# Stores of a two-layer LoRA kernel: ScalarE issues its own blocks' transfers, and the last half block leaves as two sets of 64 partitions

## The chip, the cores and the metric

The kernel runs on one core of a Trainium2 chip. TensorE does the matrix products, ScalarE and VectorE copy and round, GpSimd prepares a few constants, and SyncE issues the transfers between HBM and SBUF. The metric is the device time of one execution in microseconds. Before the change it is 74.2 us, the median of three runs (73.95 to 74.34).

## What is computed

Both layers act on a batch of 32 sequences of 32 tokens with 512 features, float32. The first adds a dense product and a gated mixture of low-rank experts, the second adds a dense product and one low-rank product whose A matrix is chosen by the sequence:

```python
def _L0_cond_ref(x, language_ids, W, Wr, A, B):
    base = einsum('btd,od->bto', x, W)
    logits = einsum('btd,ed->bte', x, Wr) + 5.0 * one_hot(language_ids, 8)[:, None, :]
    topw, topi = top_k(logits, 2)
    gates = sum(one_hot(topi, 8) * softmax(topw)[..., None], axis=-2)
    h = einsum('btd,erd->bter', x, A)                       # 8 experts, rank 16
    return base + 2.0 * einsum('bter,bte,eor->bto', h, gates, B)

def _L1_cond_ref(x, labeler_index, W, lora_A, lora_B_w):
    base = einsum('bsi,oi->bso', x, W)
    low = einsum('bsi,bir->bsr', x, lora_A[labeler_index])  # 5 labelers, rank 32
    return base + 0.5 * einsum('bsr,or->bso', low, lora_B_w)

x = x + _L0_cond_ref(x, itok_B_0_7, ...)
x = x + _L1_cond_ref(x, itok_B_0_2, ...)
```

## The kernel before

The 1024 tokens lie in the free dimension and the 512 features in four blocks of 128 partitions (K = 4). The kernel first multiplies the two layers' weights with each other (identity added to each), so that one wide product of x replaces two. Each product of float32 numbers is made of three products of rounded parts: high by high, high by low and low by high.

The tokens are worked in two chunks of 512 (CH = 2). For each chunk and each of the four feature blocks `wide(n)` and `experts_out(n)` accumulate in a PSUM bank, and `labelers_out(n)` adds the second layer's low-rank part and marks the block as done (`wide_done`). The list `BLOCKS` (lines 190 to 192) numbers these outputs: 0 to 3 are chunk 0, 4 to 6 are chunk 1, and the last block of chunk 1 is cut into two halves of 256 tokens, 7 and 8. Each whole block is 128 x 512 float32, 256 KB; each half is 128 KB.

A finished block is copied from PSUM to the SBUF tile `xy` by `out_copy`: ScalarE takes 0, 2, 4, 6 and 8 (line 301), VectorE 1, 3, 5 and 7 (line 460). Each copy raises a semaphore of its own, `out_ok[n]`. SyncE waits for these in the order of the blocks and issues one transfer each, to `out` (line 222); all of them count up `stored`, and SyncE waits for the sum at the end (line 223). That is the end of the program: behind it only the exit of the block is left, where all engines meet (shown in the profile under line 53, where the context is opened).

`out_ok` has a second reader. TensorE waits for `out_ok[0]` to `out_ok[3]` before it starts to accumulate chunk 1's blocks in the same banks (lines 654, 657, 661 and 668).

ScalarE's order between the chunks is a written one: the copies of blocks 0 and 2, then `lowT_half(1)`, which the products of the second chunk need, then blocks 4, 6 and 8. In the kernel before ScalarE issues no transfer, so all loads and stores go over SyncE's queue. The engines work their own lists in order; a semaphore wait holds up all that stands behind it on the same engine.

Of the kernel before, what the change touches and what calls it, by code (L numbers as in the profile page):

```python
# [12 lines left out]
P = 128  # L13
# [5 lines left out]
def build(nc, x, ids, lr, b0, aw, b1, out):  # L19
# [10 lines left out]
    K, T = x.shape[1], x.shape[2]  # L30
# [22 lines left out]
    with ExitStack() as ctx:  # L53
        def sb(name, shape, dt=F32):
            return ctx.enter_context(nc.sbuf_tensor(name, shape, dt))

        def sem(name):
            return ctx.enter_context(nc.semaphore(name))

        xy = sb("xy", [P, K, T])
# [56 lines left out]
        def r_raw(k, s=slice(0, RW)):  # L118
            base = NEAR if k == 0 else D
            return lr_raw[:, k, base + s.start:base + s.stop]  # L120

        def l_raw(k, s=slice(0, D)):
            return lr_raw[:, k, s]
# [4 lines left out]
        def far(k):  # L128
            return range(2, 4) if k < 2 else range(0, 2)

        def near(k):
            return range(0, 2) if k < 2 else range(2, 4)

        def pair(js):
            return slice(js[0] * P, (js[0] + 2) * P)

        def a_bank(j):
            return bank[j % K][:, part_a]

        def b_bank(j):  # L140
            return bank[4 + j % K][:, 0:RW - CUT]

        def h_bank(t):
            return bank[(7, 5, 6)[t % 3]]
# [33 lines left out]
        wide_done, out_ok, stored = sem("wide_done"), [sem(f"out_ok{n}") for n in range(CH * K + 1)], sem("stored")  # L178

        def tiles(c):  # L180
            return range(c * TPC, (c + 1) * TPC)

        def toks(c):
            return slice(c * N, (c + 1) * N)

        def blk(j):
            return slice(j * P, (j + 1) * P)

        BLOCKS = [(c, o, toks(c), bank[o]) for c in range(CH) for o in range(K)]  # L190
        c, o, s, b = BLOCKS.pop()
        BLOCKS += [(c, o, slice(s.start, s.start + HALF), b), (c, o, slice(s.start + HALF, s.stop), bank[5])]

        def acc(n):
            c, o, s, b = BLOCKS[n]
            return b[:, s.start - c * N:s.stop - c * N]
# [3 lines left out]
        @block.sync  # L200
        def _(sp):
            sp.dma_start(lr_raw[:, 0, NEAR + CUT:], lr[:, 0, NEAR + CUT:]).then_inc(first_in, 16)
            sp.dma_start(lr_raw[:, 0, 0:NEAR + CUT], lr[:, 0, 0:NEAR + CUT]).then_inc(rest_in, 16)

            sp.dma_start(lr_raw[:, 1, :], lr[:, 1, :]).then_inc(lr_in[1], 16)
            sp.wait_ge(rest_in, 16)
            sp.dma_start(lr_raw[:, 2, :], lr[:, 2, :]).then_inc(lr_in[2], 16)
            sp.wait_ge(lr_in[1], 16)
            sp.dma_start(lr_raw[:, 3, :], lr[:, 3, :]).then_inc(lr_in[3], 16)
            sp.dma_start(b0_raw[:, :, :], b0).then_inc(b0_in, 16)  # L210
            sp.wait_ge(lr_in[2], 16)
            for c in range(CH):
                for k in range(K):
                    sp.dma_start(xy[:, k, toks(c)], x[:, k, toks(c)]).then_inc(x_in[c][k], 16)
                if c == 0:
                    sp.dma_start(aw_raw[:, :, :], aw).then_inc(aw_in, 16)
                    sp.dma_start(ids_sb[:, :, :], ids).then_inc(ids_in, 16)
            sp.dma_start(b1_raw[:, :], b1).then_inc(b1_in, 16)

            for n, (c, o, s, b) in enumerate(BLOCKS):  # L220
                sp.wait_ge(out_ok[n], 1)
                sp.dma_start(out[:, o, s], xy[:, o, s]).then_inc(stored, 16)
            sp.wait_ge(stored, 16 * len(BLOCKS))

        @block.gpsimd
        def _(pool):
# [8 lines left out]
        @block.scalar  # L235
        def _(act):
            def hi(out_, in_, ok):
                act.activation(out_, in_, ACT.Copy).then_inc(ok, 1)  # L238

            act.wait_ge(top_exp_set, 1)  # L240
            act.activation(warm[:, :], top_exp[:, 0, 0:1], ACT.Exp).then_inc(warmed, 1)

            act.wait_ge(first_in, 16)
            for i, j in enumerate(far(0)):
                hi(l_hi[:, 0, blk(j)], l0_far[:, blk(i)], l0_far_hi_ok)
            act.wait_ge(rest_in, 16)
            hi(l_hi[:, 0, blk(1)], l0_near[:, blk(1)], l0_near_hi_ok)
            act.wait_ge(eye_ok, 1)
            hi(l_hi[:, 0, blk(0)], l0_near[:, blk(0)], l0_near_hi_ok)
            hi(r_hi[:, 0, part_a], r_raw(0, part_a), r0_a_hi_ok)  # L250
            for k in range(1, K):
                act.wait_ge(lr_in[k], 16)
                hi(l_hi[:, k, pair(far(k))], l_raw(k, pair(far(k))), l_far_hi_ok)
                act.wait_ge(eye_ok, k + 1)
                hi(r_hi[:, k, 0:RW], r_raw(k), r_hi_ok)
                hi(l_hi[:, k, pair(near(k))], l_raw(k, pair(near(k))), l_near_hi_ok)
            act.wait_ge(b0_in, 16)
            hi(b0_hi[:, :, :], b0_raw[:, :, :], b0_hi_ok)

            def x_half(c, ks):  # L260
                for k in ks:
                    act.wait_ge(x_in[c][k], 16)
                    hi(x_hi[:, k, toks(c)], xy[:, k, toks(c)], x_hi_ok)

            def mn_half(j):
                act.wait_ge(a_done, j + 1)
                hi(mn_hi[:, j, part_a], a_bank(j), mn_hi_ok)
                act.wait_ge(b_done, j + 1)
                hi(mn_hi[:, j, part_b], b_bank(j), mn_hi_ok)

            x_half(0, range(K))
            act.wait_ge(aw_in, 16)
            hi(mn_hi[:, :, RW:D + NW], aw_raw[:, :, :], aw_hi_ok)
            for j in range(K):
                mn_half(j)
            x_half(1, range(K))
            act.wait_ge(a_done, K + 1)
            hi(cd[:, 0, part_a], a_bank(K), cd_hi_ok)
            act.wait_ge(b_done, K + 1)
            hi(cd[:, 0, part_b], b_bank(K), cd_hi_ok)  # L280

            def h_out(t):
                act.wait_ge(h_done, t + 1)
                act.activation(hb[:, t, :], h_bank(t)[:, 0:NW], ACT.Copy).then_inc(hb_ok, 1)  # L284

            def gate_exp(c):
                act.wait_ge(gap_ok, c + 1)
                act.activation(top_exp[:, c * TPC:(c + 1) * TPC, 1], gap[:, c * TPC:(c + 1) * TPC], ACT.Exp).then_inc(exp_ok, 1)

            def hgT_half(c):  # L290
                act.wait_ge(hgT_done, c + 1)
                hi(hgT_hi[:, c, :], bank[4 + c], hgT_hi_ok)

            def lowT_half(c):
                act.wait_ge(lowT_done, c + 1)
                hi(lowT[:, c, :], bank[4][0:3 * R1, :], lowT_hi_ok)

            def out_copy(n):
                c, o, s, b = BLOCKS[n]
                act.wait_ge(wide_done, n + 1)  # L300
                act.activation(xy[:, o, s], acc(n), ACT.Copy).then_inc(out_ok[n], 1)  # L301

            for t in tiles(0):
                h_out(t)
            gate_exp(0)
            for t in tiles(1):
                h_out(t)
            hgT_half(0)
            gate_exp(1)
            act.wait_ge(b1_in, 16)  # L310
            hi(b1_stack[:, :], b1_raw[:, :], b1_hi_ok)
            lowT_half(0)
            hgT_half(1)
            for n in range(0, K, 2):
                out_copy(n)
            lowT_half(1)
            for n in range(K, len(BLOCKS), 2):
                out_copy(n)

        @block.vector  # L320
        def _(dve):
# [102 lines left out]
            def hgT_half(c):  # L424
                dve.wait_ge(hgT_hi_ok, c + 1)
                lo(hgT_lo[:, c, :], bank[4 + c], hgT_hi[:, c, :], hgT_lo_ok)
# [25 lines left out]
            def lowT_half(c):  # L452
                dve.wait_ge(lowT_hi_ok, c + 1)
                rows = slice(2 * R1, 3 * R1)
                lo(lowT[rows, c, :], bank[4][rows, :], lowT[rows, c, :], lowT_lo_ok)

            def out_copy(n):
                c, o, s, b = BLOCKS[n]
                dve.wait_ge(wide_done, n + 1)
                dve.tensor_copy(xy[:, o, s], acc(n)).then_inc(out_ok[n], 1)  # L460
# [10 lines left out]
            pick_labeler(0)  # L471
            lowT_half(0)
            hgT_half(1)
            for n in range(1, K, 2):
                out_copy(n)
            pick_labeler(1)
            lowT_half(1)
            for n in range(K + 1, len(BLOCKS), 2):
                out_copy(n)

        @block.tensor
# [236 lines left out]
```

## Time and profile before

| what | value |
|---|---|
| median of three runs | 74.2 us |
| the profiled execution | 74.63 us |
| its span, first to last instruction | 72.6 us |
| granted TensorE clock | 1.00 |
| busy: PE / PEld / DVE / ACT | 95% / 86% / 57% / 26% |
| DMA, mean over the span | 102 GB/s, all on one hardware queue (q1) |

A span of 72.6 us is what the instructions take; the 2.03 us between it and the execution's own time lie around it. PE is TensorE's products and PEld its weight loads, DVE is VectorE, ACT is ScalarE, and SPq is SyncE's queue of transfers. A transfer has three moments in such a profile: the issue on an engine, the packets that the DMA engines move, and the landing, when its semaphore has its full count.

### The profile page before, as it was taken

Reading aid. Unit: us, or ns where it says so; the run is one execution under the profiler, and the core shown is the slowest. Engines: PE = TensorE matmul, PEld = TensorE weight load, DVE = VectorE, ACT = ScalarE, POOL = GpSimd, SP = SyncE. Lnnn points to the kernel's source line nnn. Section 1 sums busy time; section 2 is a strip of 40 time slices with the busy share of each in tenths; the row PEclk is TensorE's granted clock in tenths of the full one; section 3 lists DMA queues with packets and bytes.
Section 4 is the critical chain, followed back from the end, with each engine's and each line's share of the span. In section 5 each row is a group of like instructions: output and inputs, shape, how many; then the busy total and the mean of one; then the engine's idle time right before and its main releaser. Section 6 shows DMA issues by size and latency. Waiting matters only on the chain.

```text
span 72.6 us, 1053 instructions
## 1 busy us (share of the span) xinstructions
PE 69.1 (95%) x400; PEld 62.2 (86%) x400; DVE 41.3 (57%) x109; ACT 26.0 (36%) x56; POOL 0.8 (1%) x8
## 2 busy tenths in 40 slices
PE   4999999999999999999999999999999999999960
PEld 1379999999999999999998988888888887889940
DVE  0096865999999800099209899946159960303200
ACT  5277545996896223232252100005050000305020
POOL 4000000000000000000000000000000000000000
PEclk9999999999999999999999999999999999999999
DMA  0898799998100000000000000000009600000942
GB/s 2 281 395 266 248 271 352 376 376 308 34 0 0 0 0 0 0 5 9 0 0 0 0 0 0 0 0 0 0 0 335 243 9 0 0 0 0 351 155 72
DMA packets 3716, 7.42 MB, mean 102 GB/s; under 512 B 544, under 2 KB 800, under 8 KB 3712
## 3 DMA queue, kind: packets, MB, share of 16 engines
q1 hardware_dynamic: 3712, 7.37, 29.3%
q8 instruction: 3, 0.05, 0.3%
q14 instruction: 1, 0.01, 0.0%
HBM read 5.27 MB, written 2.10 MB: 101 GB/s over the span
## 4 chain that ended last, share of the span: by engine, by line
PE 95%; ACT 1%; issue 0%; DVE 0%
PE ps L484 93%; PE ps L516 1%; PE ps L529 1%; ACT xy L301 1%; DVE zeros L331 0%
## 5 line engine op out<-in xcount | busy, mean ns | idle before, releaser
L484 PE MATMUL ps<-x_hi,mn_hi 128*128 128x512 f32 (+1 forms) x36 | 13.5, 375 | 0.0
L484 PE MATMUL ps<-x_hi,mn_lo 128*128 128x512 f32 (+1 forms) x36 | 13.2, 367 | 0.0
L484 PE MATMUL ps<-x_lo,mn_hi 128*128 128x512 f32 (+1 forms) x36 | 13.2, 366 | 0.0
L484 PE MATMUL ps<-mn_lo,x_hi 128*128 128x296 f32 x32 | 9.5, 298 | 0.0
L484 PE MATMUL ps<-mn_hi,x_lo 128*128 128x296 f32 x32 | 9.5, 298 | 0.0
L484 PE MATMUL ps<-mn_hi,x_hi 128*128 128x296 f32 x32 | 9.5, 298 | 0.0
L484 PE MATMUL ps<-r_hi,l_hi 128*128 128x288 f32 (+1 forms) x32 | 7.9, 338 | 0.0
L484 PEld LDWEIGHTS ps<-x_hi,mn_lo 128*128 128x128 f32 x36 | 6.8, 188 | 1.2
L484 PE MATMUL ps<-r_lo,l_hi 128*128 128x288 f32 (+1 forms) x32 | 7.7, 334 | 0.0
L484 PEld LDWEIGHTS ps<-x_lo,mn_hi 128*128 128x128 f32 x36 | 6.8, 189 | 1.0
L484 PEld LDWEIGHTS ps<-x_hi,mn_hi 128*128 128x128 f32 x36 | 6.8, 188 | 1.0
L238 ACT ACTIVATE lowT<-ps 96x512 fp32r<-96x512 f32 x2 | 1.2, 594 | 16.8 <-PE ps L529 16.8
L484 PE MATMUL ps<-r_hi,l_lo 128*128 128x288 f32 (+1 forms) x32 | 7.0, 321 | 0.0
L484 PE MATMUL ps<-hgT_hi,cd 128*128 128x512 f32 (+1 forms) x18 | 6.5, 368 | 0.0
L284 ACT ACTIVATE hb<-ps 128x296 f32<-128x296 f32 x8 | 3.3, 418 | 8.6 <-PE ps L484 8.5
L484 PEld LDWEIGHTS ps<-r_hi,l_hi 128*128 128x128 f32 x32 | 5.9, 205 | 0.4 <-DVE r_hi L333 0.4
L484 PEld LDWEIGHTS ps<-mn_hi,x_hi 128*128 128x128 f32 x32 | 6.0, 189 | 0.0
L484 PEld LDWEIGHTS ps<-mn_hi,x_lo 128*128 128x128 f32 x32 | 6.0, 189 | 0.0
L484 PEld LDWEIGHTS ps<-mn_lo,x_hi 128*128 128x128 f32 x32 | 6.0, 189 | 0.0
L460 DVE COPY xy<-ps 128x512 f32<-128x512 f32 (+1 forms) x4 | 2.4, 622 | 6.3 <-PE ps L484 6.3
L484 PEld LDWEIGHTS ps<-r_lo,l_hi 128*128 128x128 f32 x32 | 5.9, 205 | 0.0
L301 ACT ACTIVATE xy<-ps 128x512 f32<-128x512 f32 (+1 forms) x5 | 2.6, 553 | 9.3 <-PE ps L484 9.3
(77 smaller groups left out, 108.2 us busy)
## 6 DMA issues: line engine op xcount, KB each, us to landing
xy<-in_x SPq DMA_DIRECT2D x8, 256.0 KB, 5.4
out<-xy SPq DMA_DIRECT2D x7, 256.0 KB, 2.4
lr_raw<-in_lr SPq DMA_DIRECT2D x3, 592.0 KB, 4.2
lr_raw<-in_lr SPq DMA_DIRECT2D x1, 320.0 KB, 3.3
lr_raw<-in_lr SPq DMA_DIRECT2D x1, 272.0 KB, 2.9
aw_raw<-in_aw SPq DMA_DIRECT2D x1, 272.0 KB, 5.6
b_raw<-in_b SPq DMA_DIRECT2D x1, 256.0 KB, 5.9
out<-xy SPq DMA_DIRECT2D x2, 128.0 KB, 1.7
```

Source lines behind the costliest of these rows:

```text
L238: act.activation(out_, in_, ACT.Copy).then_inc(ok, 1)
L284: act.activation(hb[:, t, :], h_bank(t)[:, 0:NW], ACT.Copy).then_inc(hb_ok, 1)
L301: act.activation(xy[:, o, s], acc(n), ACT.Copy).then_inc(out_ok[n], 1)
L460: dve.tensor_copy(xy[:, o, s], acc(n)).then_inc(out_ok[n], 1)
L484: return nc.tensor.matmul(to, stationary, moving, start=start, stop=stop)
L516: last = nc.tensor.transpose(bank[4 + c][:, blk(i)], hb[:, t, hg_cols], ident[:, :])
L529: last = nc.tensor.transpose(bank[4][0:3 * R1, blk(i)], low_x3[:, t, :, :].rearrange("p h r -> p (h r)"), ident[:, :])
```

## The change

ScalarE issues the transfer of each block that it has copied, right behind the copy and on its own queue: it waits for its own `out_ok[n]` and then starts the transfer. SyncE keeps the transfers of VectorE's blocks. The last half block, 8, is split by partitions: ScalarE sends partitions 0 to 63, SyncE partitions 64 to 127, both after `out_ok[8]`. There are now ten stores in place of nine, and SyncE's last wait counts them all. The two new functions only name the lists of blocks; who copies what, and in which order, is as before.

```diff
--- before.py
+++ after.py
@@ -191,6 +191,13 @@
         c, o, s, b = BLOCKS.pop()
         BLOCKS += [(c, o, slice(s.start, s.start + HALF), b), (c, o, slice(s.start + HALF, s.stop), bank[5])]
 
+
+        def scalar_copies(c):
+            return list(range(0, K, 2)) if c == 0 else list(range(K, len(BLOCKS), 2))
+
+        def vector_copies(c):
+            return list(range(1, K, 2)) if c == 0 else list(range(K + 1, len(BLOCKS), 2))
+
         def acc(n):
             c, o, s, b = BLOCKS[n]
             return b[:, s.start - c * N:s.stop - c * N]
@@ -217,10 +224,14 @@
                     sp.dma_start(ids_sb[:, :, :], ids).then_inc(ids_in, 16)
             sp.dma_start(b1_raw[:, :], b1).then_inc(b1_in, 16)
 
-            for n, (c, o, s, b) in enumerate(BLOCKS):
+            for n in vector_copies(0) + vector_copies(1):
+                c, o, s, b = BLOCKS[n]
                 sp.wait_ge(out_ok[n], 1)
                 sp.dma_start(out[:, o, s], xy[:, o, s]).then_inc(stored, 16)
-            sp.wait_ge(stored, 16 * len(BLOCKS))
+            c, o, s, b = BLOCKS[-1]
+            sp.wait_ge(out_ok[len(BLOCKS) - 1], 1)
+            sp.dma_start(out[P // 2:P, o, s], xy[P // 2:P, o, s]).then_inc(stored, 16)
+            sp.wait_ge(stored, 16 * (len(BLOCKS) + 1))
 
         @block.gpsimd
         def _(pool):
@@ -299,6 +310,10 @@
                 c, o, s, b = BLOCKS[n]
                 act.wait_ge(wide_done, n + 1)
                 act.activation(xy[:, o, s], acc(n), ACT.Copy).then_inc(out_ok[n], 1)
+                act.wait_ge(out_ok[n], 1)
+
+                mine = slice(0, P) if n < len(BLOCKS) - 1 else slice(0, P // 2)
+                act.dma_start(out[mine, o, s], xy[mine, o, s]).then_inc(stored, 16)
 
             for t in tiles(0):
                 h_out(t)
@@ -311,10 +326,10 @@
             hi(b1_stack[:, :], b1_raw[:, :], b1_hi_ok)
             lowT_half(0)
             hgT_half(1)
-            for n in range(0, K, 2):
+            for n in scalar_copies(0):
                 out_copy(n)
             lowT_half(1)
-            for n in range(K, len(BLOCKS), 2):
+            for n in scalar_copies(1):
                 out_copy(n)
 
         @block.vector
@@ -471,11 +486,11 @@
             pick_labeler(0)
             lowT_half(0)
             hgT_half(1)
-            for n in range(1, K, 2):
+            for n in vector_copies(0):
                 out_copy(n)
             pick_labeler(1)
             lowT_half(1)
-            for n in range(K + 1, len(BLOCKS), 2):
+            for n in vector_copies(1):
                 out_copy(n)
 
         @block.tensor
```

On ScalarE, from the last rounding ahead of the output copies to the end of the list, before (`xy` is the SBUF tile of the results, `ps` the PSUM banks):

```order
L238 ACTIVATE hgT_hi<-ps 128x512 [waits hgT_done]
L301 ACTIVATE xy<-ps 128x512 [waits wide_done] x2
L238 ACTIVATE lowT<-ps 96x512 [waits lowT_done]
L301 ACTIVATE xy<-ps 128x512 [waits wide_done] x2
L301 ACTIVATE xy<-ps 128x256 [waits wide_done]
```

The same stretch now:

```order
L249 ACTIVATE hgT_hi<-ps 128x512 [waits hgT_done]
L312 ACTIVATE xy<-ps 128x512 [waits wide_done]
L316 DMA out<-xy 128x512 [waits out_ok0]
L312 ACTIVATE xy<-ps 128x512 [waits wide_done]
L316 DMA out<-xy 128x512 [waits out_ok2]
L249 ACTIVATE lowT<-ps 96x512 [waits lowT_done]
L312 ACTIVATE xy<-ps 128x512 [waits wide_done]
L316 DMA out<-xy 128x512 [waits out_ok4]
L312 ACTIVATE xy<-ps 128x512 [waits wide_done]
L316 DMA out<-xy 128x512 [waits out_ok6]
L312 ACTIVATE xy<-ps 128x256 [waits wide_done]
L316 DMA out<-xy 64x256 [waits out_ok8]
```

Between two copies there is now a wait for ScalarE's own copy and a DMA, and one more DMA, of 64 rows, stands behind the last copy.

On SyncE, the stores, before:

```order
L222 DMA out<-xy 128x512 [waits out_ok0]
L222 DMA out<-xy 128x512 [waits out_ok1]
L222 DMA out<-xy 128x512 [waits out_ok2]
L222 DMA out<-xy 128x512 [waits out_ok3]
L222 DMA out<-xy 128x512 [waits out_ok4]
L222 DMA out<-xy 128x512 [waits out_ok5]
L222 DMA out<-xy 128x512 [waits out_ok6]
L222 DMA out<-xy 128x256 [waits out_ok7]
L222 DMA out<-xy 128x256 [waits out_ok8]
```

And now:

```order
L230 DMA out<-xy 128x512 [waits out_ok1]
L230 DMA out<-xy 128x512 [waits out_ok3]
L230 DMA out<-xy 128x512 [waits out_ok5]
L230 DMA out<-xy 128x256 [waits out_ok7]
L233 DMA out<-xy 64x256 [waits out_ok8]
L53 UNCONDITIONAL_BRANCH [waits stored]
```

Blocks 0, 2, 4 and 6 have left SyncE's list, and half block 8 stands there with 64 rows.

## Rows read from the trace of the kernel before

**Rows 1.** The page, chain that ended last: shares of the span by engine and line.

```profile
PE 95%; ACT 1%; issue 0%; DVE 0%
PE ps L484 93%; PE ps L516 1%; PE ps L529 1%; ACT xy L301 1%; DVE zeros L331 0%
```

**Rows 2.** Timeline, 70.0 to 72.6: start us, us, engine line op out<-in xcount [idle before <-releaser].

```profile
69.83 0.28 PE L484 MATMUL ps<-lowT,b_stack 96*128 96x256 f32 x1
70.14 0.38 ACT L301 ACTIVATE xy<-ps 128x256 f32<-128x256 f32 x1 [3.20 <-PE ps L484]
70.55 0.33 SPq L222 DMA_DIRECT2D out<-xy  x1
```

**Rows 3.** SyncE's queue, waits over the whole span: total us, times, longest.

```profile
SPq L222 <- ACT xy L301: 52.4, 3, 40.0
SPq L53 <- DMA out<-xy: 1.4, 1, 1.4
```

**Rows 4.** The output tensor from 70.5: the last transfer's issue (duration ns) and landing.

```profile
L222 SPq DMA_DIRECT2D out<-xy x1: 332/332/332, 70.6 to 70.6; - x1
DMA to landing us min/median/max: 1.7/1.7/1.7
```

**Rows 5.** Stretches: us, busy of PE, PEld, DVE, ACT, POOL, PEclk, DMA share, GB/s.

```profile
71.20:71.30 0.10, 0.00 (x0) 0.00 (x0) 0.00 (x0) 0.00 (x0) 0.00 (x0) 1.00 0.00 0
71.30:71.40 0.10, 0.00 (x0) 0.00 (x0) 0.00 (x0) 0.00 (x0) 0.00 (x0) 1.00 0.14 51
71.40:71.50 0.10, 0.00 (x0) 0.00 (x0) 0.00 (x0) 0.00 (x0) 0.00 (x0) 1.00 0.76 266
71.50:71.60 0.10, 0.00 (x0) 0.00 (x0) 0.00 (x0) 0.00 (x0) 0.00 (x0) 1.00 0.99 338
71.60:71.70 0.10, 0.00 (x0) 0.00 (x0) 0.00 (x0) 0.00 (x0) 0.00 (x0) 1.00 1.03 348
71.70:71.80 0.10, 0.00 (x0) 0.00 (x0) 0.00 (x0) 0.00 (x0) 0.00 (x0) 1.00 0.78 256
71.80:71.90 0.10, 0.00 (x0) 0.00 (x0) 0.00 (x0) 0.00 (x0) 0.00 (x0) 1.00 0.19 52
71.90:72.00 0.10, 0.00 (x0) 0.00 (x0) 0.00 (x0) 0.00 (x0) 0.00 (x0) 1.00 0.00 0
```

**Rows 6.** DMA queues from 70 to 72.6: packets, and the share of 16 engines.

```profile
DMA packets 147, 0.13 MB, mean 50 GB/s; under 512 B 19, under 2 KB 147, under 8 KB 147
```

**Rows 7.** Line 53, the block's exit: duration ns min/median/max, first and last start.

```profile
L53 SPq COMPARE_BRANCH  x1: 33/33/33, 72.3 to 72.3; - x1
...
L53 SPq EVENT_SEMAPHORE  x1: 17/17/17, 72.6 to 72.6; - x1
L53 ACTq EVENT_SEMAPHORE  x1: 17/17/17, 72.6 to 72.6; - x1
```

**Rows 8.** ScalarE's timeline from 53 on.

```profile
53.19 1.09 ACT L301 ACTIVATE xy<-ps 128x512 f32<-128x512 f32 x2 [3.03 <-PE ps L484]
62.19 0.60 ACT L238 ACTIVATE lowT<-ps 96x512 fp32r<-96x512 f32 x1 [7.91 <-PE ps L529]
65.86 1.09 ACT L301 ACTIVATE xy<-ps 128x512 f32<-128x512 f32 x2 [3.07 <-PE ps L484]
```

**Rows 9.** TensorE's first products of blocks 4 and 6 (timelines of 54.5:54.8 and 61.5:62).

```profile
54.69 0.42 PE L484 MATMUL ps<-x_hi,mn_hi 128*128 128x512 f32 x1
...
61.91 0.48 PE L484 MATMUL ps<-x_hi,mn_hi 128*128 128x512 f32 x1
```

**Rows 10.** SyncE's issues of blocks 5, 6 and 7 (timelines of short stretches).

```profile
66.86 0.43 SPq L222 DMA_DIRECT2D out<-xy  x1
67.34 0.45 SPq L222 DMA_DIRECT2D out<-xy  x1
68.68 0.33 SPq L222 DMA_DIRECT2D out<-xy  x1
```

**Rows 11.** SyncE's issues of two loads: 128 rows of 16 columns, then 96 of 512.

```profile
10.73 0.44 SPq L217 DMA_DIRECT2D ids_sb<-in_ids  x1
...
13.35 0.44 SPq L218 DMA_DIRECT2D b_raw<-in_b  x1
```

**Rows 12.** Stretches of one us from 67, columns as in rows 5.

```profile
67.00:68.00 1.00, 1.00 (x10) 1.00 (x10) 0.00 (x0) 0.00 (x0) 0.00 (x0) 1.00 0.68 256
68.00:69.00 1.00, 1.00 (x11) 1.00 (x10) 0.42 (x1) 0.00 (x0) 0.00 (x0) 1.00 1.02 381
69.00:70.00 1.00, 1.00 (x10) 0.90 (x8) 0.00 (x0) 0.00 (x0) 0.00 (x0) 1.00 0.79 281
70.00:71.00 1.00, 0.10 (x1) 0.00 (x0) 0.00 (x0) 0.38 (x1) 0.00 (x0) 1.00 0.00 0
```

**Rows 13.** The output tensor's first transfer alone, from 53.8: landing of a whole block.

```profile
DMA to landing us min/median/max: 2.1/2.1/2.1
```

## The prediction

> **What bounds the kernel now.** I read the chain of waits first, then the timeline of the last three microseconds, then SyncE's own waits, and last the DMA stretches around the end. The chain gives TensorE 95% of the span, nearly all of it the products of line 484, and one link of ScalarE [rows 1]. So for 70 us the stores can only matter where TensorE waits for them or for a copy behind them. What is left is the tail. The last product starts at 69.83, ScalarE's copy of half block 8 runs from 70.14 for 0.38 us, and SyncE starts to issue its transfer at 70.55, 0.03 us behind the copy's end, and is busy with it until 70.88 [rows 2]. The transfer lands 1.7 us after 70.55, at 72.25 [rows 4]. SyncE spends 1.4 us of that in its last wait, the one for a landing; its longest wait, 40.0 us, is the one ahead of its first store and costs nothing [rows 3]. It is released near 72.3, and the engines leave the block at 72.6 [rows 7]. From the copy's end at 70.52 to the span's end there are thus 2.1 us of tail, in which the copy's engine is idle, and the profiled execution has 74.63 - 72.6 = 2.03 us around its span.
>
> The stretches of a tenth of a microsecond cut the landing open: no data until 71.3, the first in 71.3 to 71.4, 338 to 348 GB/s in the middle, the last in 71.8 to 71.9 [rows 5]. The parts of the 1.7 us are: issue 0.33 (70.55 to 70.88), about 0.5 from the end of the issue to the data (70.88 to about 71.4), about 0.45 of data (to 71.85), and 0.4 from the last data to the landing (72.25). Only these four can get shorter.
>
> **Blocks 0 and 2.** ScalarE copies both in one stretch from 53.19 to 54.28 [rows 8]. Now between them stand a wait for the copy's own end and an issue. With SyncE's 0.33 us for an issue after a wait [rows 4], and 0.45 for one in a row of issues [rows 10], copy 2 starts about 0.4 to 0.5 us later. Copy 0 is not moved, and it is what TensorE needs for block 4, at 54.69. Copy 2 is read by TensorE ahead of block 6, whose first product starts at 61.91 [rows 9]; copy 2 then ends near 54.8, 7.1 us early. ScalarE's next work, the rounding at 62.19, comes after 7.91 us without work and waits for TensorE [rows 8]; two issues fit in seven times over. Cost 0. If that cover were gone, the price would be one issue, 0.45 us.
>
> **Blocks 4 and 6.** The same pair at 65.86 to 66.95 [rows 8]: copy 6 moves behind the issue of 4 and ends near 67.4, so its own issue starts near 67.45, where SyncE issued it at 67.34 [rows 10]. Behind ScalarE's issue of 6 stands the copy of 8, at 70.14, 2.3 us later. The transfers of 4, 5, 6 and 7 together move data from 67 until 70 and none from 70 on [rows 12]; half block 8's data start near 71.4 [rows 5]. A delay of 0.1 us for block 6 uses a fourteenth of the 1.4 us in between. SyncE's list is shorter by four transfers and would issue 5 and 7 when their copies end; block 7 it already issues without a transfer just ahead of it, at 68.68 [rows 10]. Cost 0, gain 0. The queue's length is not what ends last.
>
> **Half block 8.** Both engines wait for `out_ok[8]`. SyncE starts its issue at 70.55 as before. ScalarE waits for a semaphore that it raises itself at 70.52; nothing in the trace shows such a wait ahead of an issue, so between 0 and the 0.03 us that SyncE takes to see it, I take the latter. The issues run side by side. The price of an issue for 64 rows isn't in the trace. The nearest rows are two loads that stand behind another issue: 128 rows of 16 columns 0.44 us, 96 rows of 512 columns 0.44 us [rows 11]. A quarter fewer rows, and many more bytes, change nothing, so the issue stays at 0.33; the lower end is half of it, a gain of 0.17.
>
> Issue to data, 0.5 us: nothing shows how it goes with the rows. Ends: unchanged, or halved (a gain of 0.25). The issue next to it didn't go with the rows, so I take the value near zero, a gain of 0.05.
>
> Data, 0.45 us: the DMA engines' share in the middle of the transfer is 0.99 to 1.03 [rows 5], so they have no idle time that a second queue could fill. The bytes are the same 128 KB. Gain 0. A second set of completion packets comes on top: the tail has 147 packets, 19 of them under 512 B [rows 6], and would have about 16 more of the small kind. Even at the full share of one data packet each (0.39 us of share for some 128 data packets on 16 engines, about 0.05 us per packet) that is at most 0.05 us. I count it at 0, since a small packet carries next to nothing.
>
> The Trainium skill has a rule that speaks against this part (DMA: Bandwidth & Descriptors, section "Rules for kernel authors"): don't split a transfer by partition halves, for both halves spray over the same 16 DMA engines and serialize, so one transfer of 128 partitions does as well. The full share above agrees with it. By that rule the data and the start give nothing, and the sum would be 0 in place of -0.05.
>
> Last data to landing, 0.4 us, and 0.35 from there to the span's end: the later of two landings releases SyncE, each with the same way. 0, or worse by what the later one lags. ScalarE reaches the block's exit near 70.95, 1.3 us ahead of SyncE.
>
> **Sum.** 0 + 0 + (0 to -0.17, taken 0) + (0 to -0.25, taken -0.05) + 0 = -0.05 us. On the profiled execution's 74.63 that is 74.58. That execution lies 0.43 above the median of 74.2; the same difference on the median gives 74.15. With a measurement that tells about 0.5% from no change, 0.37 us here, this is no change.
>
> **Rivals.**
> *What goes with the rows, halves.* Issue and start both take half for 64 rows, on two engines at once: -0.17 - 0.25 = -0.42 us, 73.8. For it: these 0.8 us do lie bare in the tail. Against: the rows of the two loads, and that the landing of a whole block alone took 2.1 us against 1.7 for a half one with the same number of rows [rows 4, 13], so the bytes explain 0.4 us of any difference there is (128 KB at 348 GB/s is 0.38).
> *The two issues collide.* Before, two transfers were never started at once. If what follows an issue serves one transfer at a time, the later half is behind the earlier by the step between two issues in a row, 67.34 - 66.86 = 0.48 us [rows 10], and the end waits for the later: 74.2 + 0.48 = 74.7, slower. It decides from a lag of 0.37 us on; below that it stays within no change. For it: in the trace back-to-back issues take 0.43 to 0.45 and those after a wait 0.33 [rows 10], so an issue does feel another before it. Against: that is on one engine, whose own issuing may be the whole reason.
> *A second hardware queue costs outside the span.* All of this kernel's transfers are on one hardware queue now, and 2.03 us lie around the span. If a queue's share of those is up to half, the execution pays 1.0 us more and the span nothing: 75.2. For it: ScalarE used no queue before. Against: no row ties those 2.03 us to a queue.
> *The change doesn't do what it says* would be a trace in which half 8 still leaves in one piece; the order of instructions excludes it.
>
> **How the numbers follow.** No change, 74.15: 0.62. Own range 73.95 to 74.4, the lower end with part of the start's gain, the upper with a lag of 0.2 us of the later half. Halving, 73.8: 0.16. Collision, 74.7: 0.12. Outside cost, 75.2: 0.10. The outer range goes from 73.8 to 74.7. The chance of faster takes the halving case nearly whole, 0.15; slower takes the outside case whole and most of the collision, 0.21; the rest, 0.64, is within 0.5%.
>
> **What would show it.** The changed trace should have ten stores, five issued by ScalarE's queue, and the DMA section a second hardware queue. ScalarE's gap between the copies 0 and 2 should be 0.4 to 0.5 us, and TensorE's first products of blocks 4 and 6 should stay at 54.7 and 61.9, give or take 0.1. The two 64-row issues should both start within 0.1 us of the copy's end and take 0.3 to 0.45 us; both landings at 1.6 to 1.75 us after them. If the landings come at 1.3 us, the halving is right; if the later one is at 2.1 or more, the collision; if the span is the same and the time longer, the second queue. The prediction is wrong in its base if TensorE's chain moves at all: a gap ahead of blocks 4 to 6, or an idle time of the rounding at 62.19 that ends with an issue.

## The result, and the profile after

The changed kernel takes 75.10 us (median of six executions, 74.88 to 75.19) against 74.19 for the kernel before (73.95 to 74.76, six): the ratio is 1.0116, 95% interval 1.0088 to 1.0143. It is slower by 0.9 us, and the forecast was no change, 74.15. The same kernel was run again later beside others: 74.93 against 74.35, ratio 1.0058 (1.0023 to 1.0094). Both say slower; they differ in how much, and what lies between them is told below.

The profiled execution after took 75.11 us with a span of 73.3, against 74.63 and 72.6 before. The DMA section of the page now has a second hardware queue, q10, where before there was q1 alone:

```profile
q1 hardware_dynamic: 3072, 6.25, 25.5%
q10 hardware_dynamic: 656, 1.11, 4.3%
```

The timeline of the tail after (start us, us, engine, line, op):

```profile
69.95 0.28 PE L499 MATMUL ps<-lowT,b_stack 96*128 96x256 f32 x1
70.27 0.38 ACT L312 ACTIVATE xy<-ps 128x256 f32<-128x256 f32 x1 [2.67 <-PE ps L499]
70.68 0.53 SPq L233 DMA_DIRECT2D out<-xy  x1
70.68 0.56 ACTq L316 DMA_DIRECT2D out<-xy  x1
```

Against [rows 2]: the last product is 0.12 us later (69.95 for 69.83), the copy 0.13 (70.27 for 70.14), and both issues start 0.03 us behind the copy's end, as one did before. But they take 0.53 and 0.56 us in place of 0.33 [rows 4]. Line 316, ScalarE's half, and line 233, SyncE's, have these landings, counted from the issue:

```profile
L316 ACTq DMA_DIRECT2D out<-xy x1: 557/557/557, 70.7 to 70.7; - x1
DMA to landing us min/median/max: 2.2/2.2/2.2
...
L233 SPq DMA_DIRECT2D out<-xy x1: 530/530/530, 70.7 to 70.7; - x1
DMA to landing us min/median/max: 2.0/2.0/2.0
```

Each half, with half the bytes, lands later than the whole did (1.7). The stretches of a tenth of a microsecond after (columns as in [rows 5]):

```profile
71.80:71.90 0.10, 0.00 (x0) 0.00 (x0) 0.00 (x0) 0.00 (x0) 0.00 (x0) 1.00 0.29 72
...
72.20:72.30 0.10, 0.00 (x0) 0.00 (x0) 0.00 (x0) 0.00 (x0) 0.00 (x0) 1.00 0.92 236
...
72.40:72.50 0.10, 0.00 (x0) 0.00 (x0) 0.00 (x0) 0.00 (x0) 0.00 (x0) 1.00 0.45 93
72.50:72.60 0.10, 0.00 (x0) 0.00 (x0) 0.00 (x0) 0.00 (x0) 0.00 (x0) 1.00 0.57 113
```

The data start near 71.85, 1.15 us behind the issue (before: 0.8). Four fifths of the engines' time in the last of these stretches go to one packet of instructions (on a queue of its own, q14); the stores' packets are through just behind 72.5, so their stream is 0.7 us long (before: 0.5). With the engines 0.92 busy they move 236 GB/s, where before 1.03 went with 348 [rows 5]: a packet of 1 KB is 1024 bytes, and 16 engines x 0.92 x 1024 / 236 is 64 ns for it, before it was 16 x 1.03 x 1024 / 348 = 48 ns.

The two halves are moved one behind the other. Of the stretches 72.0 to 72.1 and 72.3 to 72.4 the DMA section shows one store queue each, q1 of SyncE and then q10 of ScalarE (packets, MB, share of 16 engines):

```profile
q1 hardware_dynamic: 21, 0.02, 90.4%
...
q10 hardware_dynamic: 24, 0.02, 106.2%
```

ScalarE's first packets come after 72.1, though both issues began at 70.68. The end:

```profile
L53 SPq EVENT_SEMAPHORE  x1: 17/17/17, 73.3 to 73.3; - x1
```

From the copy's end to the span's end it is 73.3 - 70.65 = 2.65 us, before 72.6 - 70.52 = 2.08 (against [rows 7]): about 0.55 us of the loss are in the tail, in the profile. I use "tail" for this distance from here on. Spans and landings are given to 0.1 us, so differences between two tails of less than 0.1 us mean nothing.

### The profile page after: what moved, and what is told of

Read it like the earlier page. It is cut to its first block, busy times and chain, and to the rows that moved or that the text cites. A ratio compares the mean times of both kernels' runs of the same rounds, so it can differ in the third digit from the quotient of the medians.

```text
span 73.3 us, 1054 instructions
## 1 busy us (share of the span) xinstructions
PE 69.2 (94%) x400; PEld 62.2 (85%) x400; DVE 41.2 (56%) x109; ACT 26.1 (36%) x56; POOL 0.8 (1%) x8
## 4 chain that ended last, share of the span: by engine, by line
PE 94%; ACT 1%; issue 0%; DVE 0%
PE ps L499 92%; PE ps L531 1%; PE ps L544 1%; ACT xy L312 1%; DVE zeros L346 0%
```

## The experiments

Two questions stood at the start: is it the split of the last half block, or the second queue? And then: what in the split?

**Which part of the change.** First, the changed kernel with half block 8 whole, from SyncE:

```diff
-            sp.dma_start(out[P // 2:P, o, s], xy[P // 2:P, o, s]).then_inc(stored, 16)
-            sp.wait_ge(stored, 16 * (len(BLOCKS) + 1))
+            sp.dma_start(out[:, o, s], xy[:, o, s]).then_inc(stored, 16)
+            sp.wait_ge(stored, 16 * len(BLOCKS))
...
-                mine = slice(0, P) if n < len(BLOCKS) - 1 else slice(0, P // 2)
-                act.dma_start(out[mine, o, s], xy[mine, o, s]).then_inc(stored, 16)
+                if n < len(BLOCKS) - 1:
+                    act.dma_start(out[:, o, s], xy[:, o, s]).then_inc(stored, 16)
```

> The changed kernel with half block 8 sent whole by SyncE; ScalarE still sends blocks 0, 2, 4 and 6. Theory S (the split is the cost: both last issues took 0.53 to 0.56 us in place of 0.33, and the packets of the halves 70 to 80 ns in place of 46): the last issue is 0.33 us again, it lands 1.7 us after, and the time is within 0.3 us of the kernel before, about 74.2 to 74.4. Theory Q (a second hardware queue costs time, wherever it lies): the time stays near 75.0 whatever the tail does. Half each: 74.6.

Measured: 74.17 against 74.26, ratio 0.9992 (0.9971 to 1.0014). The timeline of its tail, and the last transfer's landing:

```profile
69.78 0.38 ACT L312 ACTIVATE xy<-ps 128x256 f32<-128x256 f32 x1 [2.67 <-PE ps L499]
70.19 0.33 SPq L233 DMA_DIRECT2D out<-xy  x1
...
DMA to landing us min/median/max: 1.8/1.8/1.8
```

The issue is 0.33 us again and the tail 72.3 - 70.16 = 2.1. ScalarE's four other transfers are still there, and no cost of theirs can be measured.

Then the split alone, in the kernel before:

```diff
-            for n, (c, o, s, b) in enumerate(BLOCKS):
+            for n, (c, o, s, b) in enumerate(BLOCKS[:-1]):
...
-            sp.wait_ge(stored, 16 * len(BLOCKS))
+            c, o, s, b = BLOCKS[-1]
+            sp.wait_ge(out_ok[len(BLOCKS) - 1], 1)
+            sp.dma_start(out[P // 2:P, o, s], xy[P // 2:P, o, s]).then_inc(stored, 16)
+            sp.wait_ge(stored, 16 * 10)
...
+                if n == len(BLOCKS) - 1:
+                    act.wait_ge(out_ok[n], 1)
+                    act.dma_start(out[0:P // 2, o, s], xy[0:P // 2, o, s]).then_inc(stored, 16)
```

> The kernel before, with only half block 8 split over ScalarE (partitions 0 to 63) and SyncE (64 to 127); all whole blocks stay with SyncE. Theory S: all of the loss is here, the later landing 2.0 to 2.2 us after its issue, the time 74.8 to 75.1. Theory Q: about 75.0 too, for the second queue is used as well; the landing then tells: 1.7 us if the split is innocent.

Measured: 74.99 against 74.26, ratio 1.0087 (1.0062 to 1.0113). Its last issues:

```profile
70.66 0.53 SPq L225 DMA_DIRECT2D out<-xy  x1
70.66 0.56 ACTq L307 DMA_DIRECT2D out<-xy  x1
```

The landings came at 2.0 and 2.3, and the tail is 73.3 - 70.63 = 2.7. This is the changed kernel's tail, without the rest of the change.

The changed kernel with half block 8 whole from ScalarE (`act.dma_start(out[:, o, s], ...)` for every n, none on SyncE):

> The changed kernel with half block 8 sent whole by ScalarE. Theory S: one issue of 0.33 us on ScalarE, landing at 1.7 us, about 74.2 to 74.4, as when SyncE sends it whole. Theory Q: near 75.0. A third possibility, that ScalarE's queue is slower at the end than SyncE's, would show as a landing of 1.9 us or more and a time 0.2 us or more above the run in which SyncE sends it.

Measured: 74.10 against 74.26, ratio 0.9984 (0.9956 to 1.0013). Issue 0.34 us, landing 1.7. ScalarE's queue is as good at the end as SyncE's, and no better.

The kernel before with block 0 alone moved to ScalarE:

> The kernel before, with block 0 alone sent by ScalarE, in the middle of the kernel where nothing waits for it. The tail is untouched. Theory S: no change, 74.2. Theory Q: a second queue in the program costs its price even here, 0.2 to 0.9 us above the kernel before, outside the span or ahead of 54 us.

Measured: 74.11 against 74.26, ratio 0.9998 (0.9976 to 1.0020). A second hardware queue has no price that these runs can see, inside the span or around it. By these four runs it is the split that costs, and not the queue.

**What in the split: two at once, or 64 rows.** The kernel before with only one of the halves stored, by SyncE (`sp.dma_start(out[0:P // 2, o, s], xy[0:P // 2, o, s])`); partitions 64 to 127 of half block 8 are left out of the output:

> The kernel before, with only partitions 0 to 63 of half block 8 stored, by SyncE; the other 64 partitions of it are left out, so 64 KB of the output are missing. Theory C (two issues at the same moment slow each other): with no second issue the issue is 0.33 us and the packets 46 ns; the landing is 1.5 us or less, the time 0.1 to 0.25 us under the kernel before. Theory R (a transfer of 64 rows is itself slow): the issue takes 0.53 us alone, or the packets 70 ns, or both; issue and packets together would put the landing at about 1.8 us.

Measured: 74.53 against 74.19, ratio 1.0030 (0.9996 to 1.0064). Half the bytes, no second issue, and not faster. The last issue of this kernel, its landing, and two stretches:

```profile
70.27 0.53 SPq L225 DMA_DIRECT2D out<-xy  x1
...
DMA to landing us min/median/max: 2.0/2.0/2.0
```

```profile
71.40:71.50 0.10, 0.00 (x0) 0.00 (x0) 0.00 (x0) 0.00 (x0) 0.00 (x0) 1.00 0.33 82
71.50:71.60 0.10, 0.00 (x0) 0.00 (x0) 0.00 (x0) 0.00 (x0) 0.00 (x0) 1.00 0.72 184
```

The issue of 64 rows takes 0.53 us alone, the data start 1.15 us behind it, and the engines move 184 GB/s at 0.72 of their time: 64 ns per packet. Theory C falls; both marks of the split are there without a neighbour. The landing, 2.0, is later than the 1.8 of theory R, which had left out the late start.

The same with the even partitions (`0:P:2`), the odd ones left out:

> As the run with partitions 0 to 63 alone, but the 64 even partitions are stored and the odd ones left out: the same bytes and rows, drawn from all over the 128 partitions. Theory L (rows that lie in one half of the partitions share the way out of SBUF): packets of 46 ns here and 70 ns there. Theory C: 46 ns in both. If 64 rows as such are slow, 70 ns in both.

Measured: 74.55 against 74.19, ratio 1.0041 (1.0013 to 1.0068). Its last issue, landing, and two stretches:

```profile
70.11 0.55 SPq L225 DMA_DIRECT2D out<-xy  x1
...
DMA to landing us min/median/max: 1.9/1.9/1.9
```

```profile
71.30:71.40 0.10, 0.00 (x0) 0.00 (x0) 0.00 (x0) 0.00 (x0) 0.00 (x0) 1.00 0.67 236
71.40:71.50 0.10, 0.00 (x0) 0.00 (x0) 0.00 (x0) 0.00 (x0) 0.00 (x0) 1.00 0.94 318
```

The issue is as long, and the data again start 1.2 us behind it, but a packet takes 16 x 0.94 x 1024 / 318 = 48 ns. So there are two things in one: a long issue and late start that go with the number of rows, and slow packets that go with which rows they are.

The packets of 64 and 48 ns agree with it in direction. It also fits the changed kernel: there the halves go one behind the other, and each at the 64 ns of a half alone.

Both halves from SyncE, one behind the other:

> The kernel before, with half block 8 sent as partitions 0 to 63 and then 64 to 127, both by SyncE, one issue behind the other. Theory C: issues of 0.33 and 0.45 us, packets of 46 ns, the second landing 0.48 us after the time of a whole one less what half the bytes save (0.2): +0.3 us, 74.5. Theory R: issues of 0.53 each, +0.6 to 0.8 us, 74.8 to 75.0.

Measured: 75.47 against 74.19, ratio 1.0141 (1.0078 to 1.0204). The issues took 0.53 and 0.59 us, each landing came 2.0 us after its issue, and the tail was 73.7 - 70.67 = 3.0. Theory R had the issue right; the time came out above even its range of 74.8 to 75.0, since the tail alone adds 0.95 and the late moment described below added to it in this profile (its copy began at 70.29).

Half block 8 cut by tokens, 128 rows of 128 tokens on each engine (`s.start:s.start + P` on ScalarE, `s.start + P:s.stop` on SyncE, all partitions):

> The kernel before, with half block 8 cut by tokens in place of partitions: ScalarE sends the first 128 tokens of all 128 partitions, SyncE the last 128, both at once. Theory C: both issues again take 0.53 to 0.56 us, one half's data start some 0.3 us after the other's, and the time is 0.3 to 0.9 us above the kernel before. Theory R: issues of 0.33 us, packets at full pace, no change, 74.2 (within 0.15).

Measured: 74.19 against 74.19, ratio 0.9982 (0.9950 to 1.0015). Its two issues and their landings:

```profile
70.18 0.33 SPq L225 DMA_DIRECT2D out<-xy  x1
70.19 0.37 ACTq L307 DMA_DIRECT2D out<-xy  x1
...
DMA to landing us min/median/max: 1.6/1.7/1.8
```

Two issues at the same moment cost each other 0.04 us at most. The two transfers of half the bytes land at 1.6 and 1.8, around the 1.7 of the whole, and the tail is 72.4 - 70.15 = 2.25. Here too SyncE's data begin first, near 71.05, and ScalarE's behind 71.1. So going one behind the other costs two halves little by itself, 0.15 to 0.2 us of tail at most and nothing that the times show; and the split gains nothing.

The split into even and odd partitions on the two engines:

> The kernel before, with half block 8 split over the two engines by even partitions (ScalarE) and odd ones (SyncE) in place of lower and upper. Theory L: the issues are still 0.53 to 0.56 us, the packets 46 to 50 ns in place of 65 to 70, and the later landing comes at 2.05 to 2.15 us in place of 2.2 to 2.3; the time is 74.7 to 74.9, 0.1 to 0.2 us under the split into lower and upper. If the slow packets cost nothing because the two halves overlap: the same as lower and upper, 75.0.

Measured: 74.59 against 74.35, ratio 1.0031 (0.9996 to 1.0067); issues 0.55 and 0.58 us, landings 1.9 and 2.1. The later landing is 0.1 to 0.2 us ahead of those of lower and upper (2.2 and 2.3), as theory L has it, and the tail is 73.6 - 70.99 = 2.6, hardly shorter than theirs. The time lies under the 74.7 to 74.9 that theory L expected; whether the kernel is slower than before at all isn't clear from this interval.

**Which row counts.** What was still open was why the two loads of [rows 11] had shown nothing. In the next three kernels blocks 0 to 3 are sent one at a time in the middle of the kernel, where nothing waits for them:

```diff
+            shares = {0: (slice(0, 96), slice(96, P)), 2: (slice(0, P // 2), slice(P // 2, P))}
+            sent = 0
             for n, (c, o, s, b) in enumerate(BLOCKS):
                 sp.wait_ge(out_ok[n], 1)
-                sp.dma_start(out[:, o, s], xy[:, o, s]).then_inc(stored, 16)
-            sp.wait_ge(stored, 16 * len(BLOCKS))
+                for part in shares.get(n, (slice(0, P),)):
+                    if 0 < sent < 6:
+                        sp.wait_ge(stored, 16 * sent)
+                    sp.dma_start(out[part, o, s], xy[part, o, s]).then_inc(stored, 16)
+                    sent += 1
+            sp.wait_ge(stored, 16 * sent)
```

> The kernel before, with blocks 0 to 3 sent one transfer at a time in the middle of the kernel, each behind the landing of the one before: block 0 as 96 and 32 partitions, block 1 whole, block 2 as 64 and 64, block 3 whole. Nothing waits for them. Theory R1 (only the full 128 rows get the short issue): 0.33 us for the whole ones, 0.5 or more for 96, 32, 64 and 64. Theory R2 (the issue gets longer the fewer rows a transfer has): 96 rows near 0.4, 64 near 0.53, 32 above 0.6. Theory R3 (96 is harmless, as the load of 96 rows before took no longer than one of 128): 96 at 0.33, 64 at 0.53. Packets of 2 KB: 85 ns with 128 rows, 110 to 130 with 64 rows of one half.

The issues of this kernel of 96, 32, 64 and 64 rows (start us, us); those of 128, left out here, take 0.35 and 0.36:

```profile
53.51 0.34 SPq L227 DMA_DIRECT2D out<-xy  x1
55.61 0.33 SPq L227 DMA_DIRECT2D out<-xy  x1
...
60.18 0.53 SPq L227 DMA_DIRECT2D out<-xy  x1
62.47 0.47 SPq L227 DMA_DIRECT2D out<-xy  x1
```

Not the full 128 against the rest (R1), nor the fewer the longer (R2): 96 and 32 rows are as short as 128, and 64 is long. Of the three, R3 had 96 and 64 right. The time, a single execution of 74.35, says nothing here.

With the shares 48 and 80 rows of block 0, 16 and 112 of block 2:

> As the run with blocks 0 to 3 sent one at a time, but block 0 as 48 and 80 partitions and block 2 as 16 and 112. There, only the transfers of 64 rows had an issue of 0.47 to 0.53 us; 32, 96 and 128 rows took 0.33 to 0.35. Theory 64 (a count of 64 is an odd one out): 0.33 to 0.35 for all four shares. Theory D (something the counts 32, 96 and 128 have in common, as being multiples of 32, makes them short, and 64 isn't the only long one): at least one of 16, 48, 80 and 112 takes 0.47 us or more.

Its issues (start us, us) of 48 and 80 rows, and of 16 and 112:

```profile
53.69 0.33 SPq L227 DMA_DIRECT2D out<-xy  x1
55.63 0.33 SPq L227 DMA_DIRECT2D out<-xy  x1
...
60.77 0.32 SPq L227 DMA_DIRECT2D out<-xy  x1
62.35 0.32 SPq L227 DMA_DIRECT2D out<-xy  x1
```

All four are short. Of the eight counts that are multiples of 16, 16 to 128, only 64 is long.

And with block 0 as 64 and 64 rows, block 2 as partitions 32 to 95, 0 to 31 and 96 to 127:

> Blocks 0 to 3 one at a time, block 0 as partitions 0 to 63 and 64 to 127, block 2 as partitions 32 to 95, then 0 to 31, then 96 to 127. Theory 64: the long issue comes with the count, wherever the transfer stands in the list and whichever partitions it takes: 0.47 to 0.53 us for three transfers, 0.33 to 0.36 for the rest. Theory P (it belongs to block 2's place in the list or to its address in the tiles): block 0's shares take 0.33 us, block 2's 0.5 whatever their size. Packets: 64 rows out of the middle (two quarters of different halves) are quicker than 64 of one half if the halves have ways out of their own: 85 to 110 ns against 145.

Its issues (start us, us) in the order 64, 64, 128, 64 (from the middle), 32:

```profile
53.15 0.56 SPq L227 DMA_DIRECT2D out<-xy  x1
55.46 0.47 SPq L227 DMA_DIRECT2D out<-xy  x1
58.10 0.37 SPq L227 DMA_DIRECT2D out<-xy  x1
60.21 0.54 SPq L227 DMA_DIRECT2D out<-xy  x1
62.33 0.35 SPq L227 DMA_DIRECT2D out<-xy  x1
```

The long issue goes with the count of 64, wherever the transfer stands and whichever partitions it takes. So does the late start: in these three kernels the data of the five transfers of 64 rows begin 1.05 to 1.2 us behind the issue, those of all other counts 0.75 to 0.85. The stretches that hold the first (lower 64), the third (128) and the fourth transfer (middle 64) whole give the time of a packet of 2 KB, as share x length x 16 engines / packets:

```profile
54.00:55.30 1.30, 1.30 (x8) 1.09 (x7) 1.30 (x5) 0.00 (x0) 0.00 (x0) 1.00 0.44 101
...
58.60:59.80 1.20, 1.20 (x7) 0.98 (x6) 0.00 (x1) 0.00 (x0) 0.00 (x0) 1.00 0.57 219
...
61.00:62.10 1.10, 1.10 (x9) 0.96 (x8) 0.00 (x0) 0.58 (x1) 0.00 (x0) 1.00 0.32 119
```

0.44 x 1.3 x 16 / 64 = 143 ns for the lower half, 0.57 x 1.2 x 16 / 128 = 86 for all, 0.32 x 1.1 x 16 / 64 = 88 for the middle, which takes half of its rows from either half.

Last, the split by partitions with another count: 96 rows on SyncE, 32 on ScalarE (`0:96` and `96:P`):

> The kernel before, with half block 8 split by partitions again, but SyncE takes 96 (0 to 95) and ScalarE 32 (96 to 127). Theory 64 (most of the loss is the long issue and late start of 64-row transfers): both issues take 0.33 to 0.37 us, the later landing comes at 1.8 to 1.95 us, and the time is within 0.3 us of the kernel before, 0.3 us or more under the kernel with two times 64. Theory H (any split by partitions loses, as each share draws on a part of the ways out of SBUF): landing at 2.1 us or more, 0.4 to 0.6 us above the kernel before.

Measured: 74.27 against 74.21, ratio 1.0008 (0.9971 to 1.0044). Its issues and landings:

```profile
70.16 0.33 SPq L225 DMA_DIRECT2D out<-xy  x1
70.16 0.40 ACTq L307 DMA_DIRECT2D out<-xy  x1
...
DMA to landing us min/median/max: 1.7/1.8/1.9
```

Two queues, two shares by partitions, the same bytes, and no loss that the times show; the interval leaves room for 0.3 us. Both issues are short, though ScalarE's 0.40 is above the expected 0.37, and the data begin 0.8 us behind them, as for the whole. The tail in this profile is 72.5 - 70.13 = 2.4, between the 2.1 of the whole and the 2.65 of two times 64. By one profile each, about 0.3 of the 0.55 us thus go with the count of 64. The rest isn't shown one by one: the packets of this run take 61 ns on average (the engines' shares from 70.9 to 71.7 add up to 0.49 us on 16 engines, for 128 packets), so the price of packets from one half is a part of it.

**The part that isn't in the tail.** The tail explains 0.55 us, the first comparison had 0.9. The rest lies at the very start. In the changed kernel TensorE's first products of real data, 288 columns each, follow one another at about 0.24 us until past 6 us; in the kernel with half block 8 whole from SyncE at 0.13 us from 5.4 on. Two products of each, after and then the other:

```profile
5.58 0.44 PE L499 MATMUL ps<-r_lo,l_hi 128*128 128x288 f32 x1
5.82 0.50 PE L499 MATMUL ps<-r_hi,l_hi 128*128 128x288 f32 x1
```

```profile
5.36 0.30 PE L499 MATMUL ps<-r_lo,l_hi 128*128 128x288 f32 x1
5.50 0.29 PE L499 MATMUL ps<-r_hi,l_hi 128*128 128x288 f32 x1
```

288 columns in 0.24 us are 1.2 per ns, the pace of the level of 1.2 GHz; the granted clock in the rows of that stretch is 1.00 in both kernels, so the pace of the products shows this and the clock column doesn't. Up to there TensorE had done nearly the same in both: eight products on zeros from 1.0 us on, and products of real data from 4.0. The copy of half block 8 then began at 70.27 against 69.78. To see whether this belongs to the kernel, the changed kernel was run again:

> The changed kernel, once more. The tail (copy's end to span's end) is 0.53 us longer than before; the median was 0.9 longer. What is left lay around 5 to 7 us, where TensorE's products followed each other at 0.24 us until 6.7 us in place of 5.3. Theory E (that moment is the luck of an execution): medians of more executions lie at 74.7 to 74.85, 0.5 above before. Theory F (it belongs to the kernel): 75.1 again, and the profile again shows the late moment.

Measured: 74.93 against 74.35, single times from 74.40 upward. Its profiled execution (75.16) has the same tail, issues of 0.53 and 0.56, landings 2.0 and 2.2, and again a late copy, at 70.31. The median lies between the two theories. The kernel before has the late moment too: its products of 288 columns come at 0.24 us until 6.2 in the profile that the prediction used, which fits its 74.63 where the median is 74.2. So the split isn't needed for it. The five profiles of kernels whose last half block leaves in two 64-row transfers all have a last copy at 70.25 or later, and of the rest only the kernel before has one past 70.1 (the kernel with the unequal last blocks aside, whose products are longer); that is one profile each. The spans of the executions that have no profile say more. With a tail of 2.65 us in each, the twelve executions of the changed kernel in this comparison, with spans from 72.6 on, began their last copy from 69.6 on, six of them by 70.1; those of the kernel before, with spans of 72.1 to 73.2 and a tail of 2.1, between 69.6 and 70.7. That is an estimate, and by it both kernels have early and late moments. Whether the split makes the late ones more frequent stays open. What holds is: the tail costs about 0.55 us, and the three comparisons of this tail gave 0.9, 0.7 and 0.6.

**A smaller last block.** The tail ends with a copy and a transfer, both shorter for a smaller last block. The kernel before, with 384 and 128 tokens in place of 256 and 256:

```diff
-    HALF = N // 2
+    HALF = N - P
```

> The kernel before, with chunk 1's last feature block cut into 384 and 128 tokens in place of 256 and 256; all transfers whole and by SyncE. The last copy is 128x128 (about 0.28 us in place of 0.38) and the last transfer 64 KB in 512 B rows (data about 0.25 us in place of 0.45): 0.3 us faster, 73.9, if TensorE's products of 384 and 128 columns together take as long as twice 256. If products of 128 columns have a floor above 0.07 us, the 16 of them give the gain back: 74.2 or more.

Measured: 74.83 against 74.35, ratio 1.0063 (1.0029 to 1.0097). The copy took 0.28 us and the landing came at 1.5, as expected; the tail is 72.6 - 70.68 = 1.9, 0.2 shorter. But its products:

```profile
68.12 0.33 PE L484 MATMUL ps<-hgT_hi,cd 128*128 128x384 f32 x1
68.29 0.34 PE L484 MATMUL ps<-lowT,b_stack 96*128 96x384 f32 x1
...
68.53 0.28 PE L484 MATMUL ps<-x_lo,mn_hi 128*128 128x128 f32 x1
68.64 0.27 PE L484 MATMUL ps<-x_hi,mn_lo 128*128 128x128 f32 x1
```

Products of 128 columns follow at 0.11 us, hardly under the 0.12 of 256, and those of 384 at 0.175. A pair takes 0.285 in place of 0.24, and there are 16 pairs: 0.7 us, more than the tail gives. No version that was run is measurably faster than the kernel before.

## Why the prediction was wrong, point by point

*Blocks 0 and 2, 4 and 6, cost 0.* Right. Copy 2 began at 54.39, 1.07 us behind copy 0's start, 0.47 of it without work, and TensorE's products of blocks 4 and 6 began at 54.82 and 62.04, each 0.13 later than before [rows 9], the shift that the last product (0.12) and copy 0 (0.13) have too, so it is no wait of theirs. The run with half block 8 whole from SyncE confirms it by time.

*The moment of the issues.* Right: both at 70.68, 0.03 us behind the copy.

*The issue stays at 0.33.* This is the step that failed first. It took 0.53 and 0.56 us. The argument went from the loads of 128 and 96 rows [rows 11] to 64 as if the count were a scale. It isn't: on SyncE, from 16 to 112 in steps of 16, all counts but 64 take 0.32 to 0.35. And the range had "unchanged" as its upper end, so there was no room for a loss.

*Issue to data, a gain of 0.05.* Wrong in sign. From the start of the issue the data come 1.15 us later in place of 0.8; the longer issue is 0.2 of this, and some 0.15 come on top behind it. These go with the 64 rows as well (alone: 1.15).

*Data, gain 0.* Mis-sized: the stream grew from 0.5 to 0.7 us. I read from the full share that no faster stream was possible, which is right, but not that a packet itself can get slower. With 64 rows of one half a packet takes 64 ns in place of 48, and the halves go one behind the other, so that this holds for nearly all 128 packets: 128 packets x 16 ns / 16 engines are 0.13 us. The second set of completion packets is not what made most of the difference: with the cut by tokens it is there too, with a tail of 2.25.

*Last data to the end, 0.* Right: 0.4 us from the last data near 72.5 to the later landing (70.68 + 2.2 = 72.9), and 0.4 from there to 73.3.

The Trainium skill's rule that the halves serialize (DMA: Bandwidth & Descriptors, section "Rules for kernel authors") held: the trace has SyncE's packets from 71.85 and ScalarE's from 72.1 on. By it the sum would have been 0; what the split cost beyond that, about 0.55 us, is in the long issue, the late start and the slow packets.

*The rivals.* Halving: no part of it was seen. Outside cost: its 75.2 is nearest to the measured 75.1, and that is chance: three kernels with a second queue and whole transfers take no longer than the kernel before, and the time outside the span went from 2.03 to 75.11 - 73.3 = 1.8. Collision: its size, 0.48, is close to the 0.55 of the tail, and its sign, a later landing of 2.1 or more, came true with 2.2. The later half does start behind the earlier one, by about 0.3 us. But this isn't the cost: the tokens' halves do so too, by about 0.1 us and without a loss, two issues at once cost each other 0.04 us there, and a 64-row transfer without a neighbour is as slow in its issue, start and packets. Had I kept only the time and that sign, I would have taken nearly the right number for a wrong reason.

*The time.* 75.1 is outside the range of 73.8 to 74.7. The tail's 0.55 on 74.2 would have been at its upper edge; the late moment at the start, which no step of the prediction had, fits the rest.

## What to carry to other kernels

In this kernel the tail behind the last copy is the one place where a transfer's own latency is paid in full, so measure it as four parts (issue, issue to data, data, landing), and change it only with a row for the shape that you want to use. Don't split a store by partition halves: the two land later than the whole did. Cut by tokens, or as 96 and 32 partitions, the store cost nothing that the times show, and gained nothing. If a price for a shape isn't in the trace, leave both signs open, however smooth the neighbours look.

## What the runs showed of the hardware

- A store of 64 partitions has an issue of 0.47 to 0.59 us, and its data start about 0.3 us later, whatever its partitions, place in the list or queue. Behind a wait, stores of 16, 32, 48, 80, 96, 112 and 128 partitions have 0.32 to 0.37 on SyncE; on ScalarE, where 32 and 128 were tried, it was 0.34 to 0.40. What makes 64 special isn't shown by any run here.
- With 64 rows from one half (0 to 63 or 64 to 127) packets take 64 ns for 1 KB and 143 for 2 KB; from all 128, from every second or from 32 to 95 they take 48 and 86 to 88.
- Of two transfers that start at the same moment on the two queues, SyncE's data come first, and ScalarE's behind them (from 71.85 and from 72.1 in the changed kernel).
- A transfer of a quarter of the bytes of a block (64 KB in 128 rows) landed 1.5 us after its issue, one of half 1.7 to 1.8, a whole one of 256 KB 2.0 to 2.1.
- ScalarE's queue issues and lands a whole half block as SyncE's does (0.34 us, 1.7 us), and having it costs nothing that was measured.
- TensorE's products of 128 columns go at 0.11 us in this kernel's pattern, of 256 at 0.12: below 256 columns there is next to nothing to gain.
